# A decoder layer on one core: all five engines' blocks in a new order, with 40 instead of 71 filler matmuls

**Trace summary.** The page is one execution under the profiler, slowest core; times in us unless marked ns, Lnnn a source line. Parts: engine busy times, 40 slices in busy tenths (PEclk is TensorE's granted clock), DMA queues, the critical chain, the costliest instruction groups (busy, mean ns, idle before and its releaser), DMA issues.

```text
span 260.6 us, 4590 instructions
## 1 busy us (share of the span) xinstructions
PE 241.9 (93%) x1317; PEld 170.8 (66%) x1317; DVE 210.9 (81%) x714; ACT 169.3 (65%) x404; POOL 109.6 (42%) x198
## 2 busy tenths in 40 slices
PE   7987999999999989999999999889998999999991
PEld 2355775667778668687777668457675567676671
DVE  0899999489697778999998989988966777787843
ACT  3324692897695866766567754948688996684440
POOL 3503493455556292349824725813332022121121
PEclk9999999999998999999999999999999999999998
DMA  6960000000000000000000000000000000000102
GB/s 201 319 251 1 3 1 0 3 1 0 1 3 0 0 1 3 1 0 3 0 0 3 3 0 4 0 0 1 3 0 1 23 1 0 23 0 20 42 3 60
DMA packets 4078, 6.36 MB, mean 24 GB/s; under 512 B 339, under 2 KB 2646, under 8 KB 4054
## 3 DMA queue, kind: packets, MB, share of 16 engines
q1 hardware_dynamic: 3616, 5.47, 6.4%
q10 hardware_dynamic: 438, 0.60, 0.6%
HBM read 5.02 MB, written 1.05 MB: 23 GB/s over the span
## 4 chain that ended last, share of the span: by engine, by line
PE 50%; DVE 25%; ACT 12%; issue 9%; DMA 2%; POOL 1%; POOLq 0%; DVEq 0%; ACTq 0%
PE bank L1969 6%; PE bank L1985 5%; PE bank L1735 5%; PE bank L1847 3%; PE bank L1907 3%; PE bank L1665 2%; PE bank L1968 2%; ACT qm L616 2%; DVE stats L1138 2%; DVE acc L1205 2%; DMA R<-rpack 2%; DVE ex L1226 2%; PE bank L1745 2%; PE bank L1908 2%; DVE uc L1146 1%
## 5 line engine op out<-in xcount | busy, mean ns | idle before, releaser
L1735 PE MATMUL bank<-wtap,qsT 128*128 128x256 f32 x128 | 31.2, 399 | 0.0
L421 POOL TENSOR_TENSOR rstd<-mv,eps 128x2 f32<-128x2 f32 x16 | 3.1, 197 | 62.3 <-DVE mv L1141 62.3
L1665 PE MATMUL bank<-busy_bf 128*128 128x512 bf16 x95 | 24.9, 404 | 3.7 <-POOL busy_bf L409 1.5
L1735 PEld LDWEIGHTS bank<-wtap,qsT 128*128 128x128 f32 x128 | 24.7, 198 | 5.3 <-issue 2.0
L1969 PE MATMUL bank<-x2T,W 128*128 128x256 f32 (+1 forms) x70 | 24.1, 426 | 0.0
L786 ACT ACTIVATE scratch<-bank,W 128x256 f32<-128x256 f32 x28 | 13.1, 474 | 12.2 <-PE bank L1969 12.0
L1205 DVE SCALAR_TENSOR_TENSOR acc<-xs,W,acc 128x256 f32<-128x256 f32 x48 | 20.7, 497 | 0.0
L446 POOL TENSOR_TENSOR seg<-C,a_dt 128x512 f32<-128x512 f32 x16 | 17.4, 1110 | 6.4 <-DVE a_dt L1192 6.4
L1665 PEld LDWEIGHTS bank<-busy_bf 128*128 128x128 bf16 x95 | 9.3, 105 | 15.7 <-issue 3.7
L422 POOL TENSOR_TENSOR rstd<-rstd,neg_half 128x2 f32<-128x2 f32 x24 | 17.5, 729 | 1.9
L1777 PEld LDWEIGHTS bank<-u_dt,ex 128*128 128x128 f32 x128 | 15.5, 192 | 4.1 <-issue 3.3
(11 more groups left out here) (276 smaller groups left out, 641.9 us busy)
## 6 DMA issues: line engine op xcount, KB each, us to landing
x_all<-x SPq DMA_DIRECT2D x4, 256.0 KB, 6.2
out<-qsT SPq DMA_DIRECT2D x8, 128.0 KB, 1.8
W<-wpack SPq DMA_DIRECT2D x1, 643.0 KB, 6.9
ctx_s<-ctxT SPq DMA_DIRECT2D x1, 616.0 KB, 7.9
W<-wpack SPq DMA_DIRECT2D x1, 614.5 KB, 5.3
W<-wpack SPq DMA_DIRECT2D x1, 524.0 KB, 5.7
scratch<-tpack SPq DMA_DIRECT2D x1, 512.0 KB
C<-cpack SPq DMA_DIRECT2D x1, 388.0 KB, 3.8
```

The costliest lines, as they stand in the source:

```text
L1665: pe.matmul(b[:, :], busy_bf[:, :], busy_bf[:, :].unsqueeze(1).to_broadcast([128, 4, 128]), start=True, stop=True)
L1735: ins = pe.matmul(o, qsT[:, g * GB + j, k:k + L], wtap[:, k, :], start=False, stop=j == GB - 1 and k == TAPS - 1)
```

**Timings so far.**

| | us |
|---|---|
| median of three runs | 264.04 (263.91 to 265.39) |
| the profiled execution | 262.38 |
| its span, first to last instruction | 260.6 |
| PE busy (weight loads beside it) | 241.9 (170.8) |
| DVE busy | 210.9 |
| ACT busy | 169.3 |
| POOL busy | 109.6 |
| granted TensorE clock, mean share of full speed | 0.988 |

**Reference program.**

```python
x = layernorm(x + attn(x))            # a Mamba-2 block
x = layernorm(x + xattn(x, ctx))      # gated cross-attention on 77 context tokens
x = layernorm(x + ffn(x))             # 8 experts, the best 2 of them, and a shared one

# attn: rmsnorm, quantised in_proj -> z, xBC, dt; causal conv with 4 taps and silu on xBC;
#       dt = softplus(dt + dt_bias); y = ssd(x * dt, dt * A, B, C) + x * Dp; y = rmsnorm(y * silu(z));
#       hidden + quantised out_proj(y)
# xattn: char2sub = softmax(Q_char K_sub^T) V_sub; sub2char = softmax(Q_sub K_char^T) V_char, interpolated
#        from 77 to 128; gate = sigmoid([char2sub, sub2char] Wg + bg); gate * char2sub + (1 - gate) * sub2char
# ffn: scores = sigmoid(x gate_W), top 2 weights normalised; sum of w_e * (gelu(x W1_e + b1_e) W2_e + b2_e),
#      plus gelu(x Ws1 + bs1) Ws2 + bs2
```

**Patch.** No block is changed inside. The lists of all four engines are written in another order, `KEEP` falls from 71 filler matmuls to 40, and ACT's list has 26 table loads instead of 32. The diff, cut to the table and one piece of a list:

```diff
-KEEP = {'attend': {4: 4}, 'first_scores': {6: 4, 7: 6}, 'interpolate': {3: 2}, 'project_dt': {0: 9}, 'transpose_e1': {4: 11}, 'transpose_q': {0: 7, 1: 7}, 'transpose_x1': {4: 5, 7: 1}, 'up': {8: 1, 9: 1, 11: 1}, 'weigh_x1': {3: 3}, 'weight_sum': {0: 9}}
+KEEP = {'weight_sum': {0: 7}, 'transpose_q': {0: 7}, 'project_dt': {0: 2}, 'interpolate': {3: 2}, 'weigh_x1': {3: 3}, 'transpose_e1': {4: 7}, 'transpose_y': {6: 1}, 'attend': {4: 1}, 'first_scores': {6: 4, 7: 6}}
...
             act.preload_act_table(ACT.Gelu)
             hidden(0)
-            act.preload_act_table_set("exp_and_others")
-            first_exps(5)
-            act.preload_act_table(ACT.Gelu)
             hidden(1)
```

More of the change, by code:

```diff
@@ L1508, in _ @@
-            second_norm(0)
             taps_bc(5)
@@ L2037, in _ @@
             log_decays(0)
-            project_bc(1)
-            convolve_x(1)
-            scan_out(0)
             transpose_q(1)
             project_z(1)
+            convolve_x(1)
             values_even(0)
+            gram(0)
+            project_dt(1)
+            scan_out(0)
+            project_bc(1)
+            keys_odd(0)
             log_decays(1)
+            transpose_q(2)
+            values_odd(0)
+            project_z(2)
             gram(1)
-            keys_odd(0)
-            project_dt(1)
@@ L2048, in _ @@
[L2048 removed]
+            convolve_x(2)
+            transpose_y(0)
             project_bc(2)
+            project_dt(2)
             keys_even(1)
[L2051 to L2057 removed]
+            project_out(0)
             scan_out(1)
             log_decays(2)
[L2060 to L2062 removed]
@@ L2063, in _ @@
-            project_z(3)
+            transpose_x1(0)
+            transpose_q(3)
+            values_even(1)
+            project_dt(3)
+            keys_odd(1)
+            gram(2)
+            project_z(3)
+            project_bc(3)
+            values_odd(1)
+            transpose_y(1)
+            first_scores(0)
+            second_scores(0)
+            convolve_x(3)
+            project_out(1)
             scan_out(2)
-            project_dt(3)
-            convolve_x(3)
-            transpose_x1(0)
@@ L2081, in _ @@
-            scan_out(3)
-            weigh_x1(0)
+            transpose_y(2)
+            second_scores(1)
+            first_scores(1)
+            project_out(2)
             gram(4)
-            second_scores(1)
-            transpose_y(2)
             log_decays(4)
-            transpose_e1(0)
+            convolve_x(5)
+            interpolate(1)
+            transpose_x1(2)
             project_bc(5)
-            project_out(2)
-            attend(0)
+            transpose_e1(1)
             scan_out(4)
-            first_scores(1)
@@ L2108, in _ @@
+            project_bc(6)
+            second_scores(2)
+            scan_out(5)
             convolve_x(6)
             interpolate(2)
-            project_bc(6)
+            transpose_x1(3)
             transpose_e1(2)
@@ L2141, in _ @@
             transpose_x2(3)
+            project_out(5)
+            weigh_x1(4)
             router_logits(3)
+            scan_out(6)
+            project_z(7)
+            transpose_e1(4)
+            attend(4)
+            transpose_x1(5)
             log_decays(7)
+            second_scores(5)
+            transpose_y(6)
+            first_scores(5)
             gram(7)
-            transpose_x1(5)
-            transpose_e1(4)
-            second_scores(5)
-            weigh_x1(4)
-            attend(4)
@@ L2219, in _ @@
             up(28)
+            rows(3)
             up(29)
```

696 lines of the change are left out of this document (334 added, 362 removed).

**Forecast.** PE was taken as the bound, busy 241.9 of 260.6 us, with DVE most often making it wait. Gains 3.3 + 0 + 2.8 + 1.4 + 0 = 7.5 us gave 254.9 profiled, 256.5 median; range 250.0 to 265.0.

**Effect.** New time over old: 0.970, so faster.

The new kernel takes 256.1 us: 0.970 of the kernel before, 95% interval 0.964 to 0.976 (263.95 us in the same comparison). Of its six executions three took 255.8 to 256.7 us, and three, the profiled one among them, 260.7 to 262.2 us at a lower mean clock (0.960 to 0.978 against 0.983 to 0.993); 256.1 and the ratio are those of the first three, and the median of all six is 258.7. The prediction was 256.5.

The account below looks back on a forecast made before the run.

Parts of the forecast that it names:

- Fillers: Term for PE's fillers taken out: 3.3 us gained for the 15 later ones (bounds 0 and 3.3), 0 for 16 early ones.
- given back as waits: Rival: PE's filler places become idle, table loads were hidden, a quarter of collisions goes; 262.6 us, no difference; chance 0.18.
- The front: Term for the first 45 us: wsum ends at 13.1, PE idles 2.8 us or more; 0 (3.5 gained to 2.2 lost).
- the 1.66 us: Step: the median of the kernel before lies 1.66 us above its profiled 262.38 us; added to the forecast for the median.
- Collisions: Term for DVE passes lengthened by POOL's on the chain: 2.8 us gained, bounds 0 and 5.7.
- took half: Step in the term for DVE's collisions with POOL: half of the chain's 5.7 us goes, 2.8 us.
- the named passes: DVE's uc, y_c, x_s and e1n, whose long groups on the chain cost 5.7 us more than their short forms.
- does not do what it says: Rival: collisions stay at 5.7 us on other passes, only fillers and tables count; 259.3 us, inside the forecast's 0.53.
- Table loads: Term for six fewer loads from the first up on: 1.4 us gained, bounds 0 and 2.83.
- Later waits: Term for the new wait of DVE's second_max(0), ahead of decay_gram(2), for PE's second_scores(0): 0.
- The clock falls where fillers stood: Rival: clock falls at 13 us through convolve_x(0), costing 6.6 us against 2.8 gained; 267.8 us, 3.8 slower; chance 0.12.

Follow-up runs that it names:

- order_only: The new kernel (new order) with the old filler table of 71 fillers: 257.96 us, ratio 0.970 to the kernel before.
- five_fillers: The new kernel with five more fillers ahead of scan_out(7): 256.45 us, ratio 0.965 to the kernel before.
- sums_first: five_fillers with weight_sums(0) ahead of input_scale(0) on DVE again, as in the old order: 259.31 us, ratio 0.971 to the kernel before.
- before_front: The kernel before with eight more fillers ahead of convolve_x(0): 261.85 us, ratio 0.989 to the kernel before.
- loads_back: five_fillers with six table loads put back behind the first up, no block moved: 263.48 us, ratio 0.999 to the kernel before.
- pool_swap: The new kernel with scan_inputs(7) ahead of second_rstd(4) in POOL's queue: 257.40 us, ratio 0.968 to the kernel before.
- new_to_100: The kernel before with the new order on all engines for what order_only had done by 100 us, old table's 71 fillers: 265.19 us, ratio 1.004.
- new_to_165: The kernel before with the new order on all engines for what order_only had done by 165 us, old table's 71 fillers: 259.95 us, ratio 0.987.
- short_five: five_fillers with POOL's large passes cut to a few columns after the first group, output not the reference's: 251.08 us, ratio 0.946 to the kernel before.
- fillers_only: The kernel before (old order) with the new kernel's table of 40 fillers: 266.87 us, ratio 1.004 to the kernel before.

**Why the prediction came out right.**

The forecast of 256.5 was met by a sum whose terms were partly wrong: fillers and collisions were sized too high, and a loss of clock in the old order was left out that makes up for them. That the errors cancel is luck.

- *Fillers*: 3.3 us for the later 15 and 0 for the first 16; the 31 taken out, with five put in, are worth 1.5 us (order_only against five_fillers). The term was sized too high: more than half of it was cover, as "given back as waits" had it. PE's idle time is 16.9 us in order_only, 18.1 in five_fillers and 22.1 in the profiled execution of the new kernel, where 18 to 20 was forecast.
- *The front*: the reading of the new order was right (wsum at 13.1, the gap of 3 us, `convolve_x(0)` at 23.35, worth 0.3 us by sums_first). What it left out was the old order's loss at this place. I read from one profile that an idle stretch of 1.86 us makes no fall; in the second it did, and before_front shows 3.1 us of the old kernel's usual time there and at 82 us. I carried the 1.66 us from the profiled execution to the median over to the new kernel unchanged. The new order has no such gap ahead of `convolve_x(0)` (0.91 us or less in its profiles), and that block takes 3.72 us in all of them. By the medians this is the largest single piece of the gain that the runs isolate, and the sum had it at 0.
- *Collisions*: 2.8 us, taken as half of 5.7. The price was about right: POOL's passes cost the old order 5.5 us against before_front, or up to 1.7 more. But the new order still pays 5.0. The step that failed is "took half": the named passes became shorter, and `acc` and `ex` longer by as much. The rival "does not do what it says" is what the runs bear out best in this term; a gain of 1 or 2 us can't be excluded.
- *Table loads*: 1.4 us of 0 to 2.83. The experts' stage, loads and order together, gave 2.0 by medians, 4.5 by ratios; the loads alone were not taken out of the old order by any run. loads_back shows why a mean price misleads: the bound of 2.83, PE's idle time, left out that a load can make a new gap and a fall of the clock.
- *Later waits*: 0 was right. DVE waited 2.87 us ahead of `second_max(0)`, ended `decay_gram(2)` at 81.39, and `scan_out(2)` began at 83.27.
- *The clock falls where fillers stood*: given 0.12, and placed at 13 us, at a price of 6.6 us. At 13 us its first half came: in seven of the nine profiles with the new front (order_only, five_fillers, pool_swap, new_to_100, new_to_165, loads_back, short_five) the clock fell between 12 and 16 us. But it was back by 21 us, ahead of `convolve_x(0)`, and five_fillers came there 0.6 us later than the new kernel, counted from the weight sum's matmul. What cost time came at 175 us in the profiled execution, behind a gap of 1.17 us, some 5 us (260.7 against 255.8); four fillers of `transpose_e1(4)` and three of `attend(4)` had been taken from the 16 us ahead. Where the clock fell in the other two long executions is not shown. fillers_only fell there too, behind the same seven; order_only, which has them, did not; new_to_165, which has them, did. With five fillers in the gap none of five executions was long, but sums_first has these five too, and four of its six took 259.2 to 260.9. Of the Trainium skill's rule ("TensorE: Matmul & The Clock Gate", section "What's actually happening") that an idle array drops to 1.2 GHz these runs show both sides: the same gap with the fall and without it.

Set against before_front, five_fillers gains 0.989 - 0.965 = 0.024, 6.4 us (5.4 by the medians): fillers 1.5, the experts' stage some 2, collisions 0.5 to 2.2. What is left, 2 us or nothing, is not shown by any run; ACT's fall from 12% of the chain to 4%, not only by loads, is where I would look.

**What to carry to other kernels.**

Profile the kernel before more than once: its usual time can hold a clock fall that the one profile lacks, and a change is then credited with mending it. Look for the gaps of PE that precede dense work before placing fillers: here eight ahead of `convolve_x(0)` gave 3.1 us, while the 26 that order_only has more than five_fillers cost 1.5. Count collisions of DVE and POOL by sums over all passes, not at the long passes alone: an order found against them moved them.

**What the runs showed that I had not expected.**

The same gap in the same program, 1.86 us ahead of `convolve_x(0)`, left the clock at 2.4 GHz in one execution and at 1.2 GHz in another, where the clock was low from 24.5 us on and the block took 2.7 us longer. In the new order a gap of 3.22 us at 10 to 13 us let it stand in one execution; in five_fillers, with 3.20 us, it fell at 14 us and was back before `convolve_x(0)`, which took 3.72 us all the same:

```profile
14.00:15.00 1.00, 0.62 (x3) 0.56 (x4) 1.00 (x6) 1.00 (x5) 0.00 (x0) 0.51 0.94 364
...
25.49 3.72 PE L1729 MATMUL bank<-wtap,qsT 128*128 128x256 f32 x16
```

So what a fall costs depends on what stands behind it: 0.6 us or less beside fillers and small matmuls with slack behind them, 2.7 us in a convolution, some 5 us in the experts' stage.
